# Five edits in one kernel: window masks and expert biases on other engines, longer runs of weighted sums

### What is the reference?

```python
x = x + mean_prefix(layernorm(x))           # softmax over an all-zero causal score: the mean so far
x = x + ffn_silu_gated(layernorm(x))        # 8 experts of 512, top 2; (silu(x W1 + b1) * (x W2 + b2)) W3 + b3
x = x + attention(layernorm(x))             # 16 heads of 8, all 2048 keys
x = x + ffn_silu_gated(layernorm(x))        # the same weights again
x = x + rotary_attention(layernorm(x))      # 2 heads of 64, half of each rotated
x = x + ffn_gelu(layernorm(x))              # 8 experts of 512, top 2, gelu(x Wu + bu) Wd + bd, plus a shared expert
x = x + window_attention(layernorm(x))      # 16 heads of 8, |i - j| <= 128; adds its own input once more
x = x + ffn_gelu(layernorm(x))
```

### What was edited?

1. `route`, first layer: the three `keep_streaming` go (94 matmuls in each of two stages).
2. `experts`: VectorE no longer adds the first bias, in either layer. ScalarE reads h1 from PSUM in four activations of 128 columns, each with a bias of one value per partition, after reading the expert's number into its own register. TensorE's h1 waits for ScalarE instead of VectorE before it reuses a bank.
3. `attend`, window heads: `take_max` makes no mask product. VectorE adds the mask (`far_f`, fp32 in SBUF) and takes the maximum in one `tensor_tensor_reduce` that also writes its sums to a ring of three tiles. `scores` keeps its mask products.
4. `project_out`: TensorE turns the first normalised block without waiting for the last block's residual add; then 12 streaming matmuls into bank 4 instead of 7 into bank 7, and 5 after each of the first two blocks instead of 3 after each of four.
5. `attend_wide`: `weigh` for two pairs at once, every four key tiles, under one wait; `COPY_AT` 1 to 2.

```diff
@@ route
             shared_expert(block_steps(0))
-            if not w.shared:
-                keep_streaming(nc, m, 30)
             pe.wait_ge(chosen_ready, 1)
...
             shared_expert(block_steps(1))
-            if not w.shared:
-                keep_streaming(nc, m, 40)
             for c in range(CH):
...
                 shared_expert(between[c])
-                if not w.shared:
-                    keep_streaming(nc, m, 6)
@@ experts, TensorE
                 if not t.below(2):
-                    pe.wait_ge(h1_biased, t.j - 1)
+                    pe.wait_ge(act_done, t.j - 1)
@@ experts, VectorE
             def step(t, known):
-                e = expert_of(dve, t, known)
-                if not t.below(2):
-                    dve.wait_ge(act_done, t.j - 1)
-                add_h_bias(t, e, 0, h1_ready, w.b1_of, h1, h1_biased)
                 if gated:
+                    e = expert_of(dve, t, known)
@@ experts, ScalarE
-            def step(t, _):
+            def step(t, known):
+                e = expert_of(act, t, known)
                 if not t.is_at(LAST):
                     copy_xT(t.shifted(1))
-                act.wait_ge(h1_biased, t.j + 1)
+                act.wait_ge(h1_ready, t.j + 1)
                 if not t.below(2):
                     act.wait_ge(a_ready if gated else y_ready, t.j - 1)
-                nc.scalar.activation(act1[:, t.s % 2], h1[:, t.s % 2], w.function).then_inc(act_done, 1)
+                for f in range(FC):
+                    last = nc.scalar.activation(act1[:, t.s % 2, f, :], m.ps[:, t.s % 2, f * P:(f + 1) * P], w.function,
+                                                bias=w.b1_of(e, f))
+                last.then_inc(act_done, 1)
@@ attend, take_max
-                last = nc.tensor.matmul(bank, qs[t.s][0:ROWS, qt * P:(qt + 1) * P], ks[t.s][0:ROWS, keys],
-                                        start=True, stop=not head.MASKED)
-                if head.MASKED:
-                    last = mask_sides(bank, mask)
-                last.then_inc(max_ready, 1)
+                nc.tensor.matmul(bank, qs[t.s][0:ROWS, qt * P:(qt + 1) * P], ks[t.s][0:ROWS, keys],
+                                 start=True, stop=True).then_inc(max_ready, 1)
@@ attend, reduce_max
                 dve.wait_ge(max_ready, t.j * U + (u + 1))
-                to = part_max if U > NT else top
-                nc.vector.tensor_reduce(to[:, u:u + 1], max_bank(t, u)[:, 0:keys.stop - keys.start],
-                                        AX.X, ALU.max).then_inc(max_taken, 1)
+                if head.MASKED:
+                    if not (t.is_at(0) and u < 3):
+                        dve.wait_ge(max_taken, t.j * U + (u - 2))
+                    nc.vector.tensor_tensor_reduce(out=masked[:, (t.c * U + u) % 3, mask], in0=bank, in1=m.far_f[:, mask], scale=1.0,
+                                                   scalar=-BIG, op0=ALU.add, op1=ALU.max, accum_out=top[:, u:u + 1]
+                                                   ).then_inc(max_taken, 1)
+                else:
+                    nc.vector.tensor_reduce(part_max[:, u:u + 1], bank, AX.X, ALU.max).then_inc(max_taken, 1)
@@ project_out
-            pe.wait_ge(y_added, CHUNKS)
             norm_turn(nc, m, pe, norm, 0, 0)
-            keep_streaming(nc, m, 7)
+            pe.wait_ge(y_added, 1)
+            keep_streaming(nc, m, 12, bank=4)
             for b in range(CHUNKS):
                 if b + 1 < CHUNKS:
                     norm_turn(nc, m, pe, norm, b + 1, b + 1)
                 route_logits(nc, m, pe, norm, b, router)
-                keep_streaming(nc, m, 3)
+                if b < CHUNKS - 2:
+                    keep_streaming(nc, m, 5, bank=4)
@@ attend_wide
-    COPY_AT, TURN_AT, NEG_AT, MAX_OVER = 1, 4, 13, 12
+    COPY_AT, TURN_AT, NEG_AT, MAX_OVER = 2, 4, 13, 12
...
                 n, first = pair // PAIRS, pair % PAIRS * 2
-                pe.wait_ge(exp_ready, 2 * pair + 2)
+                if pair % 2 == 0:
+                    pe.wait_ge(exp_ready, 2 * pair + 4)
...
-                    if g % 2 and g >= 3:
+                    if g % 4 == 1 and g >= 5:
+                        weigh((g - 5) // 2)
                         weigh((g - 3) // 2)
...
+            weigh(ITEMS * PAIRS - 2)
             weigh(ITEMS * PAIRS - 1)
```

More of the change, by code:

```diff
@@ L628, in experts @@
     h2_ready = m.sem(f"{name}_h2_ready")
-    h1_biased = m.sem(f"{name}_h1_biased")
     h2_biased = m.sem(f"{name}_h2_biased")
@@ L655, in experts @@
         xsT = sb("xsT", [P, 2, P])
-        h1 = sb("h1", [P, 2, FC, P])
         h2 = sb("h2", [P, 2, FC, P]) if gated else None
@@ L1153, in attend @@
         neg_row = sb("neg_row", [3 * NT, P], BF16)
+        masked = sb("masked", [P, 3, 3 * P]) if head.MASKED else None
         out = sb("out", [P, BANK])
@@ L1233, in take_max @@
             def take_max(t, u):
-                qt, keys, mask = head.max_unit(u)
+                qt, keys, _ = head.max_unit(u)
                 bank = max_bank(t, u)[:, 0:keys.stop - keys.start]
@@ L1343, in reduce_max @@
             def reduce_max(t, u):
-                _, keys, _ = head.max_unit(u)
+                _, keys, mask = head.max_unit(u)
+                bank = max_bank(t, u)[:, 0:keys.stop - keys.start]
                 dve.wait_ge(max_ready, t.j * U + (u + 1))
-                to = part_max if U > NT else top
-                nc.vector.tensor_reduce(to[:, u:u + 1], max_bank(t, u)[:, 0:keys.stop - keys.start],
-                                        AX.X, ALU.max).then_inc(max_taken, 1)
+                if head.MASKED:
[6 more added lines that the diff above has]
+                    nc.vector.tensor_reduce(part_max[:, u:u + 1], bank, AX.X, ALU.max).then_inc(max_taken, 1)
             def negate(t):
@@ L1945, in expert_weights @@
     w.w3_of = lambda f, e: w3[:, f, bass.ds(e * D, D)]
-    w.b1_of = lambda e: b1[:, bass.ds(e * FC, FC)]
+    w.b1_of = lambda e, f: b1[:, bass.ds(e * FC + f, 1)]
     w.b2_of = (lambda e: b2[:, bass.ds(e * FC, FC)]) if layer == 0 else None
```

### What does the profiler show before the change?

One profiled execution on the slowest core, in us unless ns is written; L12 is line 12 of the kernel. 1 busy time (PEld: TensorE's weight loads), 2 busy tenths in 40 slices (PEclk: granted clock), 3 DMA queues, 4 the chain that ended last, 5 costly groups with the idle time before them and its releaser, 6 DMA issues. The chain is left out here.

```text
span 2218.0 us, 42353 instructions
## 1 busy us (share of the span) xinstructions
PE 1943.0 (88%) x12696; PEld 1073.9 (48%) x12715; DVE 1424.4 (64%) x3045; ACT 1060.5 (48%) x2109; POOL 555.5 (25%) x545
## 2 busy tenths in 40 slices
PE   6996599999999999999799589999789649998885
PEld 4894122233233233232499455544567326666574
DVE  7665688888788788882577764441533537773533
ACT  2224147777677677778232333333323516664333
POOL 2563000000000000000256326666147300000275
PEclk9999579999999999999999889999799859998998
DMA  4663200000000000000176100000345221110154
GB/s 87 209 211 106 79 11 12 12 23 12 13 12 12 13 13 22 12 1 1 42 231 204 45 0 1 1 1 1 78 112 151 67 88 46 51 40 21 42 156 138
DMA packets 107470, 131.85 MB, mean 59 GB/s; under 512 B 26251, under 2 KB 65803, under 8 KB 107275
## 3 DMA queue, kind: packets, MB, share of 16 engines
q1 hardware_dynamic: 95179, 107.88, 15.7%
q0 software_dynamic: 9984, 20.47, 3.3%
q10 hardware_dynamic: 2112, 1.05, 0.2%
HBM read 107.09 MB, written 21.76 MB: 58 GB/s over the span
## 5 line engine op out<-in xcount | busy, mean ns | idle before, releaser
L1347 DVE TENSOR_REDUCE full_part_max<-ps 128x1 f32<-128x512 f32 x1024 | 635.9, 683 | 103.0 <-PE ps L1240 102.0
L1333 ACT ACTIVATE full_p<-ps 128x512 f32<-128x512 f32 x1024 | 538.8, 602 | 269.4 <-PE ps L1253 267.3
L1240 PE MATMUL ps<-full_ks,full_qs 72*128 72x512 bf16 x1024 | 404.5, 403 | 26.2 <-DMA full_ks<-ones_bf 26.2
L1253 PE MATMUL ps<-full_qs,full_ks 75*128 75x512 bf16 x1024 | 386.0, 387 | 9.2 <-issue 4.8
L1266 PE MATMUL ps<-full_p,full_vh 128*32 128x512 f32 x2048 | 277.1, 613 | 0.8 <-ACT full_p L1333 0.7
L1253 PEld LDWEIGHTS ps<-full_qs,full_ks 75*128 75x128 bf16 x1024 | 97.9, 98 | 316.3 <-ACT full_p L1333 235.4
L1240 PEld LDWEIGHTS ps<-full_ks,full_qs 72*128 72x128 bf16 x1024 | 101.1, 99 | 188.7 <-DVE full_part_max L1347 92.8
L1347 DVE TENSOR_REDUCE window_top<-ps 128x1 f32<-128x384 f32 (+1 forms) x256 | 130.8, 536 | 69.2 <-PE ps L1231 69.0
L1211 POOL COPY full_vh<-xn 128x128 f32 (+1 forms) x16 | 4.6, 292 | 679.5 <-PE ps L1266 679.4
L1333 ACT ACTIVATE window_p<-ps 128x384 f32<-128x384 f32 (+1 forms) x256 | 117.7, 480 | 113.2 <-PE ps L1231 108.7
L1744 POOL TENSOR_TENSOR wide_total<-wide_total,wide_p 128x512 f32<-128x512 f32 x112 | 142.9, 1276 | 71.9 <-ACT wide_p L1842 66.2
(11 more groups left out here) (520 smaller groups left out, 3123.3 us busy)
## 6 DMA issues: line engine op xcount, KB each, us to landing
moe0a_experts_w<-in_L_ffn_W SPq DMA_DIRECT2D x78, 256.0 KB
moe0b_experts_w<-in_L_ffn_W SPq DMA_DIRECT2D x78, 256.0 KB
moe1a_experts_w<-in_L_ffn_WuT SPq DMA_DIRECT2D x39, 256.0 KB
moe1b_experts_w<-in_L_ffn_WuT SPq DMA_DIRECT2D x39, 256.0 KB
full_qs<-parts_scratch SPq DMA_DIRECT2D x48, 96.0 KB
full_ks<-parts_scratch SPq DMA_DIRECT2D x16, 288.0 KB
window_qs<-parts_scratch SPq DMA_DIRECT2D x48, 96.0 KB
window_ks<-parts_scratch SPq DMA_DIRECT2D x16, 288.0 KB
```

The costliest lines, as they stand in the source:

```text
L1240: last = nc.tensor.matmul(bank, qs[t.s][0:ROWS, qt * P:(qt + 1) * P], ks[t.s][0:ROWS, keys], start=True, stop=not head.MASKED)
L1253: last = nc.tensor.matmul(bank, ks[t.s][:, kt * P:(kt + 1) * P], qs[t.s][:, queries], start=True, stop=not head.MASKED)
L1333: nc.scalar.activation(p[:, ring, p_cols], exp_bank(t, v)[:, 0:queries.stop - queries.start], ACT.Exp, scale=w.scale).then_inc(exp_ready, 1)
L1347: nc.vector.tensor_reduce(to[:, u:u + 1], max_bank(t, u)[:, 0:keys.stop - keys.start], AX.X, ALU.max).then_inc(max_taken, 1)
```

### How fast was the old version?

| | |
|---|---|
| three runs | 2210.16, 2212.47, 2225.10 us, median 2212.47 |
| profiled execution | 2219.85 us; span 2218.0 us; mean granted TensorE clock .935 |
| busy in it | PE 1943.0 us (88%), DVE 1424.4 (64%), ACT 1060.5 (48%), POOL 555.5 (25%) |
| transfers | 131.85 MB, 59 GB/s on the mean |

### Faster or slower?

| | median us | ratio to before, 95% interval |
|---|---|---|
| before (four runs) | 2215.88 | |
| after (four runs) | 2162.24 | .9746 [.9702, .9791] |

The change makes the kernel 2.5% faster; the medians are 53.6 us apart. The profiled execution of after took 2163.67 us (span 2161.9, mean clock .921), 56.2 less than that of before; the forecast was 60.5 less. The work taken off adds up to 64 us between the two traces, and 8 us stand against it: 3 in the full attention, which no edit touches and which was granted half clock for 102 us instead of 96, 3 in the second layer's experts, 2 in the routes and their starts.

The account below looks back on a forecast made before the run. No engine was taken to bound the whole; each stage has its own limit. Terms -21 - 14 + 0 - 6.5 - 19 - 2 + 2 = -60.5 us, from the median 2212.47 to 2152; range 2137 to 2186.

Parts of the forecast that it names:

- Window, -21: Window attention: masking on VectorE shortens each head from 12.71 to 11.3 us, -21 us [-26 to +75].
- half rate: Rival, window attention: masked maximum runs at the two-source add's rate, .98 us each, head 17.7, total 2248; chance .07.
- the +75 us: Window attention's upper bound: .98 us per masked maximum, from the 1446 ns add, over 15 head periods.
- Gated experts, -14: Gated experts: first bias on ScalarE cuts the step from 3.05 to 2.87 us in two stages, -14 us [0 to -20].
- VectorE sets the pace by a little: Gated experts: VectorE's cycle of 3.00 us, against 2.8 for TensorE's 25 products, bounds the step.
- Second layer's experts, 0: Second layer's experts: GpSimd's 2.55 us step stays the bound over ScalarE's 2.1, change 0 us [-2 to +3].
- Wide, -6.5: Wide attention: 31 merges into runs of eight save 7.2 us, tail costs .7, -6.5 us [-4 to -8].
- .23 a merge: Wide attention: joining two runs of four saves .15 us in the run and .08 for the entry.
- Projections, -19: Three output projections: early turn ends the 4.04 us pause and streaming keeps the clock, -19 us [-5 to -20].
- 9 to 10 tenths: Output projections: expected sign in the profile, granted clock at 9 to 10 tenths once the 4.04 us pause is gone.
- Last route, -2: Last route, behind the window projection: first eight products take 3.8 us at full clock instead of 6.7; -2 us [0 to -3].
- Streaming out, +2: First layer's routes: without streaming, products run at the low clock and experts' streaming starts cold, +2 us [0 to +6].

Follow-up runs that it names:

- only_experts: The kernel before with only the first bias moved from VectorE to ScalarE in the experts; ratio to before .9957 [.9925, .9990].
- only_stream: The kernel before with only the streaming matmuls of the first layer's routes taken out; ratio to before 1.0001 [.9980, 1.0022].
- only_window: The kernel before with only the window mask moved from TensorE to VectorE; ratio to before .9903 [.9865, .9940].
- the first run of sixteen: The changed kernel with runs of sixteen column-tiled products and a ring of twelve exponentials in the wide attention, maxima's turn not moved; ratio .9758 [.9725, .9791].

### Why the prediction held, and where its steps did not

The total came out nearer than its parts, and that is luck: by the means of the table the experts gained 4 us less than forecast and the last route 2 less, the wide attention 4 more. The 7.4 us by which the profile of before exceeded its median were put down to two half-clock spells of the full attention; all fourteen profiles have such spells, 82 to 109 us together, and before with 96 lies in the middle.

**Window, -21, measured -21.9.** The mechanism held: TensorE stayed the bound, and the head fell from 12.71 to 11.10 (11.3 was forecast, with c = .52; c, the price of the new instruction, is .48). That the size came out so near is luck: 15 heads at 1.61 are 24, between the profiles of before and after it is 26, and the mean is less as the first heads are slower in some profiles. In the run with runs of sixteen the stage's entry and its first heads were granted half clock and .76:

```profile
1778.00:1808.00 30.00, 22.95 (x107) 9.36 (x108) 17.70 (x75) 5.79 (x12) 0.00 (x0) 0.50 0.14 43
1808.00:1822.30 14.30, 14.28 (x147) 8.61 (x146) 9.36 (x40) 7.52 (x17) 0.29 (x1) 0.76 0.12 43
```

The Trainium skill (VectorE: DVE Perf Modes, section "Two Vector instructions with no wait between them") counts such an operation as two instructions, and the trace agrees: a row of .07 or .08 behind each. Its cost is .02 an instruction, not the .1 or .15 that were weighed, since the read runs beside the next maximum. The price that was feared, half rate, did not come: one source in PSUM, one in SBUF, .48 for 384 columns. The 1446 ns of its upper bound were misread: they are the mean of eight adds, two of which ran while GpSimd was adding x and took 2.44 and 5.00, while the other six took .68 or .69, the price of the reduce. In the trace of before, VectorE's rows, the first with both slow adds, and GpSimd's:

```profile
1758.15 7.36 DVE L961 TENSOR_TENSOR window_in_left<-window_in_value,window_in_parts 128x512 f32<-128x512 f32 x2 [5.72 <-ACT window_in_parts L940]
...
1766.24 0.69 DVE L961 TENSOR_TENSOR window_in_left<-window_in_value,window_in_parts 128x512 f32<-128x512 f32 x1
...
1755.53 4.51 POOL L977 TENSOR_TENSOR x_res<-x_res,aob 128x2048 f32<-128x2048 f32 x1 [7.61 <-POOLq L2087]
1760.12 4.84 POOL L981 TENSOR_TENSOR x_res<-x_res,xn 128x2048 f32<-128x2048 f32 x1
```

So even two sources in SBUF are no dearer than the reduce when GpSimd is still, and the +75 us rested on a price that the rows of single instructions don't show.

**Gated experts, -14, measured -10.** Direction and bound right, a step of 2.9 instead of 2.87. The failed step is the reason: "VectorE sets the pace by a little". Loaded again to its old busy time it does not set it. What is left is the round trip through it, which is argued and has no run of its own. Whether the missing 4 us are in part the start at the low clock is open: only_experts, which keeps the streaming, has the shortest first stage with this edit (147.4), but only_stream, which starts at the low clock too, has the shortest stages of those without it (153.4 and 152.6).

**Second layer's experts, 0, measured +1.5**, inside the bounds [-2 to +3] and inside the scatter of the profiles.

**Wide, -6.5, measured -10.3.** The failed step is a term mis-sized: .23 a merge, read as exit and entry of a run. The product behind a run is .34 from its successor instead of .23 (1385.55 in the earlier trace rows); I stopped one instruction too early:

```profile
1385.89 0.40 PE L1766 MATMUL ps<-wide_q,wide_k_low 128*128 128x512 f32 x1
```

.23 and this .11 make .34 of the .355 measured, and 31 x .355 - .7 = 10.3, the measured difference; the .7 at the end shows as a wait of .69 for the last exponential in after.

**Projections, -19, measured -18.4.** Early turn and clock both count: without the streaming 6.6 are lost, with the wait 10.6. The sign "9 to 10 tenths" failed for the wide one, granted .82: its attention tiles are turned at the low clock before the edited part begins. By parts it was off, because the profile shown was one draw: its full projection (21.84) was at full clock after one block, all four others with that code took 28; its window projection (26.96) was slow, the others mostly 22. The forecast of -2.8, -8.3, -7.9 is -2.7, -7.8, -7.3 between the two traces, but -7.7, -7.1, -3.6 on the mean.

**Last route, -2, measured 0.** The failed step is that a fast projection gives the route its clock. The route began at .57 in after, behind a projection whose last products ran at full clock, and at 1.00 in only_window, with the old projection. TensorE stands 1.0 us between the two in both; what decides the clock there stays open.

**Streaming out, +2, measured 0 +- 5.** The cold start shows in after (5.64 for eighteen, first turn .9 and 1.5 us later in the stage), less in only_stream (4.60, .1 and .4 later), and so does the low clock of the table products (eight take .68 instead of .46); the ratio can't tell it. The Trainium skill (TensorE: Matmul & The Clock Gate, section "Why this matters for your kernels") has idle gaps cost the clock, and the trace agrees: the first route, where TensorE now stands still for up to 7.9 us at a time, is granted .50 in after and .91 in before. The routes last as long as before all the same (23.0 against 22.8 to 23.1), as their products wait for VectorE and GpSimd.

### What carries over to other kernels?

In a stage where one engine is wholly busy, count its matmuls start to start in the trace, the one behind a switch of kind included, and move what another engine can take: the question is only the distance to the point where that engine takes over, which a dummy instruction of chosen size measures directly. Busy time tells that distance, but not who holds up a loop of short steps; there follow the round trip. A group's mean is a price only if its instructions are alike: look at the single rows, and at what the other engines do beside the slow ones. Take stages with pauses from several profiles, as their clock can differ in each.

### What did the runs show of the hardware?

- A maximum with accumulator output over 384 fp32 columns, one source in PSUM, costs .48 us start to start, its accumulator read .07 to .08 beside the next instruction.
- Behind a pause of TensorE of 3.6 to 4.05 us, in eighteen projections, products of the first two blocks ran at half speed, some or all. With twelve streaming matmuls (up to 4.05 us at that level) the third block was fast in three of three, with seven in six of fifteen.
- A cast of four columns on VectorE took 1.17 to 1.19 us in the wide attention of every kernel with runs of eight or sixteen, in seven of eight items: those in which it started while GpSimd was adding a tile, and it ended .02 or .03 us after that add. Where no add of GpSimd ran at its start it took .17, as in all items of before. In the first run of sixteen this makes 1.17 - .17 = 1.0 of the 1.64 that TensorE waits, by estimate. The adds of 512 columns above, 2.44 and 5.00 beside GpSimd and .69 alone, show the same. No run was made for it.
- The same code's full attention took 837 to 849 us; its half-clock spells add up to 82 us in the shortest and to 109 in the longest.
